# Sums of tokens moved from TensorE to VectorE, and a shorter setup, in a fused attention and feed-forward kernel

**Profile.** The page is one execution under the profiler, slowest core; times in us unless marked ns, Lnnn a source line. Parts: engine busy times, 40 slices in busy tenths (PEclk is TensorE's granted clock), DMA queues, the critical chain, the costliest instruction groups (busy, mean ns, idle before and its releaser), DMA issues. The chain is left out here.

```text
span 959.3 us, 23220 instructions
## 1 busy us (share of the span) xinstructions
PE 923.4 (96%) x8023; PEld 808.9 (84%) x8023; DVE 765.4 (80%) x2873; ACT 586.1 (61%) x1836; POOL 411.0 (43%) x782
## 2 busy tenths in 40 slices
PE   4899999999999999999999999999999998999997
PEld 3478898989898989898888989898988886888896
DVE  4856878787878787878879787878787887888876
ACT  3246667675756666757676666666675776544543
POOL 3513444443535354444353534444444444335433
PEclk9999999999999999999999999999999999999999
DMA  9100000000000000000000000000000030000101
GB/s 324 47 1 4 5 1 2 1 2 2 2 1 2 2 2 1 2 2 2 2 2 1 1 2 2 2 2 2 2 2 1 2 100 1 23 24 30 38 23 45
DMA packets 12812, 17.02 MB, mean 18 GB/s; under 512 B 588, under 2 KB 11493, under 8 KB 12696
## 3 DMA queue, kind: packets, MB, share of 16 engines
q1 hardware_dynamic: 11992, 13.35, 4.1%
q10 hardware_dynamic: 704, 2.17, 0.6%
HBM read 11.22 MB, written 4.19 MB: 16 GB/s over the span
## 5 line engine op out<-in xcount | busy, mean ns | idle before, releaser
L1339 POOL TENSOR_SCALAR s<-s,neg_em,inv 128x256 f32<-128x256 f32 x512 | 277.9, 556 | 0.1
L926 ACT ACTIVATE s<-s,neg_m 128x256 f32<-128x256 f32 x512 | 254.4, 501 | 0.0
L1121 DVE CUSTOM_DVE_ANT_0 s<-ps_st,masks 128x256 f32<-128x256 f32 x512 | 186.2, 420 | 0.6 <-issue 0.6
L1336 POOL TENSOR_TENSOR r<-em,inv 128x12 f32<-128x12 f32 x128 | 27.1, 212 | 355.9 <-DVE inv L1153 355.9
L663 PE MATMUL ps_st<-ident,s 128*128 128x128 f32 x1024 | 134.8, 275 | 3.9 <-DVE m L1121 2.6
L924 ACT ACTIVATE em<-neg_m 128x4 f32<-128x4 f32 x128 | 26.6, 208 | 175.6 <-DVE neg_m L1126 175.6
L699 PE MATMUL ps_row<-pt,v 128*64 128x128 f32 (+1 forms) x1536 | 125.3, 312 | 0.7 <-DVE ot_lo L1139 0.7
L663 PEld LDWEIGHTS ps_st<-ident,s 128*128 128x128 f32 x1024 | 113.0, 141 | 14.0 <-issue 7.7
L1133 DVE COPY pt<-ps_st 128x512 f32<-128x512 f32 x128 | 87.5, 684 | 36.8 <-PE ps_st L663 34.9
L699 PEld LDWEIGHTS ps_row<-pt,v 128*64 128x64 f32 x1536 | 91.5, 137 | 27.7 <-issue 1.0
L926 ACT ACTIVATION_READ_ACCUMULATOR s<-s,neg_m 128x1 f32 x512 | 98.5, 192 | 0.0
(11 more groups left out here) (258 smaller groups left out, 2364.2 us busy)
## 6 DMA issues: line engine op xcount, KB each, us to landing
x_res<-in_x SPq DMA_DIRECT2D x8, 512.0 KB, 10.3
out<-f_y SPq DMA_DIRECT2D x14, 256.0 KB, 2.1
raw_k<-in_wk ACTq DMA_DIRECT2D x1, 1024.0 KB, 9.0
raw_v<-in_wv SPq DMA_DIRECT2D x1, 1024.0 KB, 10.3
raw_q<-in_wq ACTq DMA_DIRECT2D x1, 1024.0 KB, 11.9
raw_o<-in_wo SPq DMA_DIRECT2D x1, 1024.0 KB, 10.4
f_int_gate<-in_w_gate SPq DMA_DIRECT2D x1, 768.0 KB, 4.6
f_int_up<-in_w_up SPq DMA_DIRECT2D x1, 768.0 KB, 7.8
```

The source lines that it names most:

```text
L926: last = nc.scalar.activation(s[:, slot, u, :], s[:, slot, u, :], ACT.Exp, bias=neg_m[:, slot, u:u + 1], accum_out=total[:, slot, u:u + 1])
L1121: nc.vector.tensor_tensor_reduce(out=s[:, slot, u, :], in0=ps_st[k % 2][h][:, tile * WIN:(tile + 1) * WIN], in1=masks[:, at:at + WIN], sca ...
L1339: last = nc.gpsimd.tensor_scalar(s[:, slot, u, :], s[:, slot, u, :], neg_em[:, slot, u:u + 1], inv[:, slot, u:u + 1], ALU.add, ALU.mult)
```

**Old kernel.**

- median of three runs: 959.34 us
- the profiled execution, its time / its span: 961.05 / 959.3 us
- busy: PE, DVE, ACT, POOL: 923.4, 765.4, 586.1, 411.0 us
- first key projection on PE starts: 16.23 us
- wk_lo on DVE, start and duration: 12.73, 2.29 us
- row sums on PE after the first values: 32.12 us on, 8.79 us
- wo_lo on DVE, start and duration: 40.84, 2.28 us
- first mask of the scores on DVE: 60.79 us

**Computes.**

```python
def _L0_attn_ref(x, Wq, bq, Wk, bk, Wv, bv, Wo, bo):
    Q = (x @ Wq + bq).reshape(B, N, 16, 64).transpose(0, 2, 1, 3)   # K and V alike
    scores = jnp.einsum('bhid,bhjd->bhij', Q, K)
    band = jnp.abs(idx[None, :] - idx[:, None]) <= 64
    columns = jnp.where(band[None, None], scores, jnp.float32(0.0))
    attn = jax.nn.softmax(columns, axis=-1)
    out = (attn @ V).transpose(0, 2, 1, 3).reshape(B, N, 1024)
    return out @ Wo + bo
def _L0_ffn_ref(x, w_gate, w_up, w_down):          # weights are int32, times 1/127
    h = jax.nn.silu(jnp.einsum('bsd,hd->bsh', x, wg)) * jnp.einsum('bsd,hd->bsh', x, wu)
    return jnp.einsum('bsh,dh->bsd', h, wd)
x = L0_attn_x                                       # (2, 2048, 256) float32
x = x + _layernorm(_L0_attn_ref(_layernorm(x), ...))
x = x + _layernorm(_L0_ffn_ref(_layernorm(x), ...))
```

**Modification.** Setup takes the statistics of six groups of x instead of eight, and no sums. Group 6, group 7 and the sums of the shifts move to VectorE's stream at the start of attention. The sums of x over tokens, until now one-column matmuls, become 32 VectorE operations on 128x256 (sum_tiles) in macro steps 0 to 2; two small matmuls for each column then sum over the partitions. All that hangs on the sums (sum_values, turn_sums, place_sums, make_g) comes two steps later. The split of wo goes to ScalarE and GpSimd in step 0. wk is loaded and split in two halves. TensorE, ScalarE and VectorE no longer wait for GpSimd's clearing of buffers at the entry of attention; those that need a cleared buffer wait for it at its use. Late in attention, first_statistics(1) is put later on VectorE. Several setup tensors get fixed addresses in buffers that attention fills later. The core of the diff:

```diff
...
+SETUP_GROUPS = 6
...
-def sum_rows(nc, keep, x_res, g):
-
-    per_batch = TILES // BATCH
+def group_statistics(nc, keep, x_res, g):
+
+    tiles = slice(g * XG, (g + 1) * XG)
+    stats, meanvar, stat_chain = keep["stats"], keep["meanvar"], keep["stat_chain"]
+    nc.vector.wait_ge(keep["x_in"][g], 16)
     for t in range(g * XG, (g + 1) * XG):
-        nc.tensor.matmul(keep["ps_row"][t // per_batch][0:1, 0:E], keep["rstd"][:, t:t + 1], x_res[:, t, :],
-                         start=(t % per_batch == 0), stop=False)
+        nc.vector.bn_stats(stats[:, t, :], x_res[:, t, :]).then_inc(stat_chain, 1)
+    for n, t in enumerate(range(g * XG, (g + 1) * XG)):
+        nc.vector.wait_ge(stat_chain, 2 * XG * g + n + 1)
+        nc.vector.bn_aggr(meanvar[:, t, :], stats[:, t, :]).then_inc(stat_chain, 1)
+    nc.vector.wait_ge(stat_chain, 2 * XG * (g + 1))
+    nc.vector.tensor_scalar(keep["var_eps"][:, tiles], meanvar[:, tiles, 1], EPS, None, ALU.add).then_inc(keep["var_done"], 1)
+    nc.vector.tensor_copy(keep["mean"][:, tiles], meanvar[:, tiles, 0]).then_inc(keep["mean_done"], 1)
...
-            load_weight(act, "k")
+            wk_rows = dram["wk"].rearrange("(k p) n -> p k n", p=P)
+            for k in range(KE):
+                act.dma_start(raw["k"][:, k, :], wk_rows[:, k, :]).then_inc(wk_in[k], 16)
             load_weight(act, "q")
...
-            weight_hi("k")
+            for k in range(KE):
+                act.wait_ge(wk_in[k], 16)
+                nc.scalar.copy(w["k", "hi"][:, k, :], raw["k"][:, k, :]).then_inc(w_hi["k"], 1)
...
-            weight_hi("o")
...
-            for g in range(GROUPS):
+            for g in range(2):
                 tiles = slice(g * XG, (g + 1) * XG)
                 pool.wait_ge(var_done, g + 1)
                 nc.gpsimd.tensor_tensor(rstd[:, tiles], var_eps[:, tiles], half_neg[:, :], ALU.pow).then_inc(rstd_done, 1)
-                if g in (0, 2):
-                    weight_lo(pool, "v" if g == 0 else "q")
+                weight_lo(pool, "v" if g == 0 else "q")
...
-            for g in range(GROUPS):
-                statistics(g)
+            for g in range(SETUP_GROUPS):
+                group_statistics(nc, keep, x_res, g)
...
-                    weight_lo(dve, "k")
+                    for k in range(KE):
+                        dve.wait_ge(w_hi["k"], k + 1)
+                        nc.vector.tensor_tensor(w["k", "lo"][:, k, :], raw["k"][:, k, :], w["k", "hi"][:, k, :].bitcast(F32),
+                                                ALU.subtract).then_inc(w_lo["k"], 1)
...
-                if g < 2:
+                if g == 1:
 
                     dve.wait_ge(bias_done, 1)
-                    keys_lo(g * PAIRS // 2, PAIRS // 2)
-            for b in range(BATCH):
-                shift_sums(b)
-            weight_lo(dve, "o")
...
-            for g in range(ROW_GROUPS):
-                if g == 1:
-                    pe.wait_ge(w_lo["k"], 1)
-                    pe.wait_ge(xnt_lo, KE)
-                    project_keys()
-                if g == 2:
-                    pe.wait_ge(w_lo["v"], 1)
-                    project_values()
-                pe.wait_ge(rstd_done, g + 1)
-                sum_rows(nc, keep, x_res, g)
+            pe.wait_ge(w_lo["k"], KE)
+            pe.wait_ge(xnt_lo, KE)
+            project_keys()
+            pe.wait_ge(w_lo["v"], 1)
+            project_values()
...
-                if user == ("x", 1, 0):
-                    pe.wait_ge(row_out, BATCH)
-                elif user == ("x", 2, 0):
+                if user[0:2] == ("x", 2):
+                    pe.wait_ge(diag_set, user[2] + 1)
+                if user == ("r", 0):
                     pe.wait_ge(g_done, 1)
-                elif old[0] == "x":
+                if old[0] == "x":
...
-            def finish_rows():
-
-                sum_rows(nc, keep, x_res, TILES // XG - 1)
-                for b in range(BATCH):
-                    nc.tensor.matmul(keep["ps_row"][b][0:1, 0:E], keep["shift_sum"][:, b:b + 1], ones,
-                                     start=False, stop=True).then_inc(row_mm, 1)
-
-            def turn_rows():
-
-                pe.wait_ge(row_out, BATCH)
+            def sum_columns():
+
+                pe.wait_ge(sum_done, TILES)
+                pe.wait_ge(cleared, 3)
                 pe.wait_ge(xnt_lo, xnt_count(1, 1))
                 for k in range(KE):
                     for b in range(BATCH):
                         at = k * BATCH + b
-                        last = nc.tensor.matmul(ps_misc[:, at:at + 1], xsum_row[0:1, b, k * P:(k + 1) * P],
-                                                ones[0:1, 0:1], start=True, stop=True)
+                        for part in range(2):
+                            last = nc.tensor.matmul(ps_misc[:, at:at + 1], sums[:, b, part, k * P:(k + 1) * P],
+                                                    ones[:, 0:1], start=(part == 0), stop=(part == 1))
                 last.then_inc(col_mm, 1)
...
+                pe.wait_ge(wo_lo, 1)
+                pe.wait_ge(keep["bo_in"], 16)
+                pe.wait_ge(xnt_lo, xnt_count(2, 1))
...
-                if m_ in (1, 2):
-                    sum_values(m_ - 1)
-                if m_ == 3:
+                if m_ in (3, 4):
+                    sum_values(m_ - 3)
+                if m_ == 5:
...
-                if m_ == 0:
-                    turn_rows()
+                if m_ == 2:
+                    sum_columns()
...
-            pe.wait_ge(cleared, CLEARS)
-
             for k in range(2):
                 project_qk(k)
-            finish_rows()
...
+                    act.wait_ge(keep["w_in_o"], 16)
+                    nc.scalar.copy(w["o", "hi"][:, :, :], keep["raw_o"][:, :, :]).then_inc(wo_hi, 1)
+                if m_ == 2:
...
+                if m_ == 0:
+                    sum_tiles(0, 4)
+                if m_ == 1:
+                    dve.wait_ge(keep["mask_in"], 16)
+                if m_ == 3:
+                    dve.wait_ge(wo_lo, 1)
...
+                    group_statistics(nc, keep, x_res, 7)
                 if in_range(masked_now) and not output_here:
                     normalisers(2 * masked_now)
-                if m_ in (1, 2):
-                    place_sums(m_ - 1)
+                if m_ == 1:
+                    shift_sums(1)
+                    sum_tiles(16, 4)
+                if m_ == 2:
+                    sum_tiles(24, 4)
+                if m_ in (3, 4):
+                    place_sums(m_ - 3)
...
+                if m_ == 0:
+                    sum_tiles(4, 4)
                 if in_range(m_ + 1):
                     qk_lo(2 * m_ + 3)
                 if m_ == 0:
+                    sum_tiles(8, 8)
+                if m_ == 1:
+                    sum_tiles(20, 4)
+                if m_ == 2:
+                    sum_tiles(28, 4)
...
-            dve.wait_ge(cleared, CLEARS)
+            def shift_sums(b):
+
+                tiles = slice(b * TILES // BATCH, (b + 1) * TILES // BATCH)
+                shift = keep["shift"]
+                dve.wait_ge(rstd_done, 3 + b)
+                dve.wait_ge(mean_done, 4 + 4 * b)
+                nc.vector.scalar_tensor_tensor(out=shift[:, tiles], in0=mean[:, tiles], scalar=-0.5, in1=rstd[:, tiles],
+                                               op0=ALU.mult, op1=ALU.mult).then_inc(shift_chain, 1)
+                dve.wait_ge(shift_chain, 2 * b + 1)
+                nc.vector.tensor_reduce(out=keep["shift_sum"][:, b:b + 1], in_=shift[:, tiles], axis=AX.X,
+                                        op=ALU.add).then_inc(shift_chain, 1)
+                dve.wait_ge(shift_chain, 2 * b + 2)
+
+            def sum_tiles(first, count):
+
+                for t in range(first, first + count):
+                    b, n = divmod(t, TILES // BATCH)
+                    now, scale = sums[:, b, n % 2, :], rstd[:, t:t + 1]
+                    if n < 2:
+                        last = nc.vector.tensor_scalar(now, x_res[:, t, :], scale, keep["shift_sum"][:, b:b + 1], ALU.mult, ALU.add)
+                    else:
+                        dve.wait_ge(sum_done, t - 1)
+                        last = nc.vector.scalar_tensor_tensor(out=now, in0=x_res[:, t, :], scalar=scale, in1=now,
+                                                              op0=ALU.mult, op1=ALU.add)
+                    last.then_inc(sum_done, 1)
+
+            dve.wait_ge(rstd_done, 2)
+            dve.wait_ge(mean_done, 2)
             normalise_x(1)
             for k in range(2):
                 qk_lo(k)
+            group_statistics(nc, keep, x_res, 6)
+            shift_sums(0)
...
-            first_statistics(1)
...
+            first_statistics(1)
...
+            def wide_power(first, count, step):
+
+                tiles = slice(first, first + count)
+                pool.wait_ge(var_done, (first + count) // XG)
```

(90 more changed lines are left out.)

**Predicted.** Bound by setup, then VectorE's start, and by TensorE from about step 3. About 11 us won at the head, mostly given back by VectorE (13 us sums, 4.5 us statistics), keeping about 3 to 6: 954.5 us, range 950 to 958.5.

**Effect.** The kernel now needs 1.4% more time.

The changed kernel takes 972.84 us (median of 4 runs, 970.83 to 973.41), the kernel before 958.6 us beside it. The ratio is 1.0141 with a 95% interval of 1.0115 to 1.0166: the change makes the kernel slower by 1.4%, some 14 us. The profiled executions have spans of 971.3 and 959.3 us.

What follows compares the result with a forecast made beforehand.

Steps and rivals of the forecast that it cites:

- The head start: Entry of attention: reached near 35 to 37 us, 8 to 10 us earlier, with about 11 us won at the head.
- The first keys: Setup: splitting wk in halves lets the keys start 1 to 2 us earlier.
- The half clock: Entry of attention: TensorE, again idle for some us before, runs at half clock for about 5 us.
- The price of a sum: VectorE ahead of step 3: 32 sums at about 0.4 us each, 13 us in all.
- that VectorE's idle time takes the sums: Before step 3: 7.3 us idle in 45 to 55 us, about 5 us in steps 1 and 2; masks 3 to 6 us earlier.
- The wo split on GpSimd: Early attention: GpSimd's wo_lo, about 4.7 us long, may stall VectorE once more.
- That a later g costs nothing: Attention: the two steps by which g comes later should cost nothing.
- The other side: Steps 0 to 2: sums and wo_lo stall in full, about 17 us against 11 won, near 963 us; slower by over 0.3%: 0.09.
- the 4.5 us of statistics: VectorE ahead of step 3: 4.5 us of statistics taken over besides the sums.

**Why the prediction was wrong.**

The prediction was 954.5 us, 4 us faster, with a range of 950 to 958.5; the kernel takes 972.84 us, 14 us slower than the 958.6 us measured beside it. The main cause of the loss is the amount of work that the sums over tokens put on VectorE ahead of the fourth macro step (step 3): with 28 of the 32 sums left out the changed kernel took 958.7 us, 14.1 us less, and with 16 left out 966.3 us. That brings the kernel back to the time before and no further: the head start of some 10 us at the entry of attention is spent even then, in part by the split of wo on GpSimd (2 to 3 us net) and, as read from a trace, by the work on g in later steps (4.8 us).

- **The head start: right.** Attention was forecast to be entered at 35 to 37 us instead of 44.89, and TensorE's first projection there starts at 35.00 us. The first keys, forecast 1 to 2 us earlier, start at 13.55 us instead of 16.23. With wo split in setup again VectorE entered attention 2.6 us later. The half clock after the wait of 7.3 us at the entry came as forecast too: 0.50 from 35 to 39 us.
- **The price of a sum: too low.** It was put at 0.4 us and 13 us for all. The 32 took 18.6 us, of which 4.4 us are contention with GpSimd's wo_lo, the operation that makes the lo part of wo: eight sums beside it took 7.65 us, and 3.25 us with wo split in setup. Without the contention the 32 take 14.2 us, 0.44 us each. One sum took 4.88 us, held until wo_lo ended. That matches the Trainium skill, SBUF — State Buffer, section "SBUF: two separate sides": VectorE and GpSimd share a port pair as an exclusive lock, a VectorE operation with two SBUF inputs contends for it with a GpSimd operation that reads SBUF, and the one that comes second fully blocks. Here the sums read x and the accumulator from SBUF, and wo_lo reads wo and its hi part from there.
- **The step that failed: that VectorE's idle time takes the sums.** The prediction counted 7.3 us idle between 45 and 55 us and about 5 us in steps 1 and 2, and let VectorE come to the masks of step 3 some 3 to 6 us earlier than before. They start at 86.83 us instead of 80.63, 6.2 us later. VectorE had 40.8 us of work between its entry at 35.08 us and these masks, where before it had 21.6 us between 45.00 and 80.63 us. Without any idle time it would have come to them at 75.9 us, and the forecast asked for 74.6 to 77.6 us: it left next to no room for idle time in the new stream. VectorE came free at 81.40 us, and stood idle for most of another 5.4 us, since TensorE had waited for the last sum. The idle time that was counted belonged to a kernel that entered later and in which VectorE waited for TensorE; with the sums VectorE is busy for 37.85 of 39.70 us (41.7 to 81.4 us) and TensorE for 20.82. Up to step 2 the whole head start is given back and 6.5 us more. The place of the eight sums is not the reason: with them moved from ahead of the first masks to behind them the kernel took 972.82 us, the same.
- **A wait that the prediction did not price: the last sum.** The matmuls that turn the sums into columns stand ahead of the scores of step 2, and TensorE waited 4.11 us there, then ran them and the scores at a granted clock of 0.50, the 1.2 GHz level, where the 16 tiny matmuls took 3.57 us (1.84 us at the 2.4 GHz level with 28 of the sums left out). With them moved behind the work of step 2 the kernel took 967.61 us, 5.2 us less. This is part of the way in which the sums cost time, and not another cause: with 28 sums left out the same place had no wait.
- **The wo split on GpSimd: named, rightly, as a stall, and small in net.** Put back in setup it gave 2.3 us with all sums (970.53 us) and 2.3 us with 28 of them left out (956.39 us against 958.7). It does not strike the sums alone: with the 28 sums left out it held a 128x4 operation for 3.14 us, and TensorE waited 4.73 us.
- **That a later g costs nothing: wrong as far as the trace shows.** g is the small matrix made from the sums. With 28 sums left out and wo split in setup steps 0 to 2 take what they took before, though the g work has left them, and steps 2 to 5 take 4.8 us more (41.19 against 36.40). There the work stands in steps that TensorE fills nearly without a gap: two times 1.4 us of the matmuls of the sums with wv (sum_values), the small transposes, and waits of 0.37 us. It was not run by itself, with g early and all else as changed, so this size is read from the trace and not shown by a run.
- **The other side was seen, and given too little.** The prediction's way to slower put the sums and the stall in full on the path, at 963 us. The runs show that they stand there nearly in full: the 28 sums took 16.9 us on VectorE and cost 14.1 us. The kernel came 10 us above the 963. Sums and stall together took 18.6 us against 17, which is 1.6 us of it. The half clock after each new wait, the wait for the last sum, the g work in later steps and the 4.5 us of statistics stood in this sum nowhere; how the rest is shared among them no run shows.

**What to carry to other kernels.**

Idle time of an engine read from the profile before is not a budget for new work on it when the change also moves that stretch earlier: count instead the work that the in-order engine must do between two points that others wait for, and compare it with the time that is left once the head start is taken. Where that engine becomes the one that sets the pace, an operation costs nearly its whole duration (here 14.1 us for 16.9 us of sums), and the long waits of TensorE cost more than their length because it starts again at half clock. A step that needs the last of a long chain of results should not stand ahead of work that needs none of them.

**What the runs showed of the hardware.**

- A long GpSimd operation from SBUF to SBUF holds single VectorE operations until it ends, and not all of them. Beside wo_lo (4.55 to 4.80 us) one sum took 4.88 us instead of a median of 0.48. With 28 sums left out a 128x4 operation took 3.14 us beside it instead of 0.17, while the masks, which read one operand from PSUM and one from SBUF, took 0.42 us as elsewhere.
- TensorE fell to the lower clock level after the waits of 7.3, 9.5 and 4.1 us in the changed kernel, and after one of 3.2 us ahead of 46.72 us (granted clock 0.55 from 46.70 to 49.80 us). After one of 2.05 us, ahead of 71.17 us, it did not: the clock stayed at 1.00, and the eight transposes there took 1.07 us. With the 16 tiny matmuls moved behind the work of step 2 there was no long wait: TensorE did them in 1.95 us with waits of 0.50 and 0.45 us around them, and yet the eight transposes that start at 86.09 us took 1.94 us, at the lower level. With 28 sums left out the same 16 matmuls had no wait around them, and the clock stayed at the full level.
- Behind step 5 the changed kernel needs 842.6 us and the one before 844.4 us. The only edit there is the later place of first_statistics(1). The trace before has a wait of TensorE at 795 us, for a lo part of a feed-forward weight, and one of 0.48 us behind it:

```profile
PE ps_proj L851 <- DVE f_wt_gate_lo L1256: 1.2, 1, 1.2
```

No trace of the changed kernel or of its variants has either wait, and they need 841.9 to 842.6 us behind step 5. That fits the 1.8 us, but the edit was not run by itself, and before there is one trace only, of an execution 2.4 us above the median.
